# Last routed layer: four sets of expert weights on chip in place of two, the two further ones where the shared expert's parts stood

**Profiler page.** The page is one execution under the profiler, slowest core; times in us unless marked ns, Lnnn a source line. Parts: engine busy times, 40 slices in busy tenths (PEclk is TensorE's granted clock), DMA queues, the critical chain, the costliest instruction groups (busy, mean ns, idle before and its releaser), DMA issues. The chain is left out here.

```text
span 2418.0 us, 41045 instructions
## 1 busy us (share of the span) xinstructions
PE 2092.0 (87%) x14282; PEld 1593.9 (66%) x14283; DVE 1246.5 (52%) x2342; ACT 974.7 (40%) x1777; POOL 319.2 (13%) x360
## 2 busy tenths in 40 slices
PE   5999999998899596689999878689999994898964
PEld 4777777776788375456666656456777763788964
DVE  5555555555222456477777751257667664411102
ACT  3455554453332124266666622245555552110100
POOL 1111111111201000001000101111121113100002
PEclk9999999998999798699999988789999996999987
DMA  2400000003523600100000035411111103302232
GB/s 69 130 10 10 10 10 10 10 24 137 203 91 113 244 1 3 47 9 4 9 10 0 3 112 155 134 47 40 48 47 44 48 22 114 118 7 101 99 114 64
DMA packets 92719, 149.13 MB, mean 62 GB/s; under 512 B 11562, under 2 KB 68786, under 8 KB 88370
## 3 DMA queue, kind: packets, MB, share of 16 engines
q1 hardware_dynamic: 64984, 116.59, 14.4%
q10 hardware_dynamic: 23808, 20.98, 2.5%
q0 software_dynamic: 3840, 10.49, 1.4%
HBM read 103.33 MB, written 44.70 MB: 61 GB/s over the span
## 5 line engine op out<-in xcount | busy, mean ns | idle before, releaser
L709 PE MATMUL psum<-ident,L_prob 128*128 128x128 f32 x3136 | 426.6, 280 | 45.8 <-ACT L_probT L922 33.8
L709 PEld LDWEIGHTS psum<-ident,L_prob 128*128 128x128 f32 x3136 | 353.2, 142 | 159.6 <-ACT L_prob L860 81.0
L990 DVE TENSOR_REDUCE L_negmax<-psum 128x1 f32<-128x1024 f32 x256 | 301.6, 1220 | 259.8 <-PE psum L666 259.8
L860 ACT ACTIVATE L_prob<-psum,L_negmax 128x1024 f32<-128x1024 f32 x256 | 283.7, 1112 | 296.3 <-DVE L_negmax L990 296.3
L681 PE MATMUL psum<-L_probT,L_V 128*64 128x256 f32 (+2 forms) x3200 | 348.2, 389 | 0.0
L666 PE MATMUL psum<-L_K,L_Q 64*128 64x512 f32 (+1 forms) x2048 | 296.7, 419 | 15.2 <-ACT L_prob L860 7.8
L1138 DVE COPY L_probT<-psum 128x512 f32<-128x512 f32 x392 | 252.5, 685 | 68.0 <-PE psum L709 61.5
L681 PEld LDWEIGHTS psum<-L_probT,L_V 128*64 128x64 f32 (+2 forms) x3200 | 187.6, 131 | 131.5 <-issue 61.8
L922 ACT COPY L_probT<-psum 128x512 f32<-128x512 f32 x392 | 210.7, 585 | 135.7 <-PE psum L709 133.9
L666 PEld LDWEIGHTS psum<-L_K,L_Q 64*128 64x128 f32 (+1 forms) x2048 | 182.2, 188 | 78.8 <-issue 35.1
L860 ACT ACTIVATE L_prob<-L_prob,L_negmax 128x1024 f32<-128x1024 f32 x128 | 147.6, 1153 | 154.8 <-DVE L_negmax L1010 154.8
(11 more groups left out here) (348 smaller groups left out, 2744.4 us busy)
## 6 DMA issues: line engine op xcount, KB each, us to landing
L3f_up_sb<-in_L3f_up SPq DMA_DIRECT2D x8, 1888.0 KB
k_ahead<-ahead_stage ACTq DMA_DIRECT2D x32, 256.0 KB, 3.5
L0f_up_sb<-in_L0f_up SPq DMA_DIRECT2D x8, 1024.0 KB
v_ahead<-values_stage ACTq DMA_DIRECT2D x32, 256.0 KB, 2.8
L_k_raw<-k_ahead SPq DMA_DIRECT2D x16, 512.0 KB, 3.3
L_V<-v_ahead SPq DMA_DIRECT2D x16, 512.0 KB, 3.3
L3f_down_sb<-in_L3f_down SPq DMA_DIRECT2D x8, 944.0 KB
L_mraw<-in_L_mask SPq DMA_DIRECT2D x2, 2048.0 KB, 19.9
```

What stands on the lines that cost most here:

```text
L709: last = nc.tensor.transpose(TR[i][:, j * P:(j + 1) * P], prob[:, s % att.probs, kt * P:(kt + 1) * P], ident[:])
L860: nc.scalar.activation(prob[:, s % att.probs, :], src, ACT.Exp, bias=negmax[:, s:s + 1], accum_out=sums[:, s:s + 1]).then_inc(prob_ready, 1)
L990: nc.vector.tensor_reduce(negmax[:, s:s + 1], SPAN[s % 2], AX_X, ALU.max, negate=True).then_inc(max_ready, 1)
```

**Old kernel.**

| what | value |
|---|---|
| median of 3 runs (lowest, highest) | 2411.0 us (2406.76, 2411.3) |
| the profiled execution: its own time, its span in the trace | 2419.74 us, 2418.0 us |
| granted TensorE clock, mean share of full | 0.929 |
| TensorE busy over the span | 2092.0 us, 87% |
| HBM traffic over the span | 61 GB/s |
| weights of one expert in the last layer | 1888.0 KB up, 944.0 KB down |
| loads of one such pair in the whole layer | 8 of each |

**Reference program.**

```python
def _swiglu(x, gate_up, down):
    h = jnp.einsum('bsd,fd->bsf', x, gate_up)
    g, u = jnp.split(h, 2, axis=-1)
    return jnp.einsum('bsi,di->bsd', jax.nn.silu(g) * u, down)
x = hidden_states
out = _swiglu(x, shared_gate_up, shared_down)
logits = jnp.einsum('bsd,ed->bse', x, gate_weight)
probs = jax.nn.softmax(logits.astype(jnp.float32), axis=-1)
top_p, sel = jax.lax.top_k(probs, TOPK)
...
for e in range(E):
    y = _swiglu(x, experts_gate_up[e], experts_down[e])
    out = out + cw[..., e:e + 1] * y
```

**Modification.** The last routed layer gets two further sets of weights (`more=2`), four in all, and goes through its experts in groups of four. The two further sets lie at the upper end of the on-chip memory, where the shared expert's high and low parts stand until its stage ends; so they are loaded from the start of the routed stage, and the first two sets as before. The loads of expert e + 4 start when the last tile of expert e is stored. Each set has its own semaphore. With `more=0`, the two routed layers ahead of it issue the same operations as before.

```diff
--- before.py
+++ after.py
@@ -134,6 +134,9 @@
     with ctx:
         def sb(name, shape, dt=F32, where=ctx):
             return where.enter_context(nc.sbuf_tensor(name, shape, dt))
+
+        def sb_above(name, shape, dt, where):
+            return where.enter_context(nc.sbuf_tensor(name, shape, dt, side="right"))
         def sem(name):
             return ctx.enter_context(nc.semaphore(name))
@@ -1456,8 +1459,8 @@
         def split_weights(name, tiles, hid, mats, own, until_split):
-            up = [sb(name + "_up" + part, [P, tiles, KT, mats, hid], F32R, own) for part in ("_high", "_low")]
-            down = [sb(name + "_down" + part, [hid, tiles, D], F32R, own) for part in ("_high", "_low")]
+            up = [sb_above(name + "_up" + part, [P, tiles, KT, mats, hid], F32R, own) for part in ("_high", "_low")]
+            down = [sb_above(name + "_down" + part, [hid, tiles, D], F32R, own) for part in ("_high", "_low")]
             up_raw = sb(name + "_up_raw", [P, tiles, KT, mats, hid], F32, until_split)
             down_raw = sb(name + "_down_raw", [hid, tiles, D], F32, until_split)
             loaded = [shared(f"ff_loaded{i}") for i in range(2)]
@@ -1634,7 +1637,7 @@
         moved = {"scattered": 0, "gathered": [0, 0]}
         def routed_experts(name, kind, tiles, hid, choices, own_down=True, bo=False, shared_expert=None,
-                           kv=None):
+                           kv=None, more=0):
@@ -1653,12 +1656,15 @@
             loads = 1 + own_down + biased
             outer = ExitStack()
             with outer:
-                up = sb(name + "_up_sb", [P, 2, tiles, KT, mats, hid], F32, outer)
-                down = sb(name + "_down_sb", [hid, 2 if own_down else 1, tiles, D], F32, outer)
+                group = GROUP + more
+                up_sb = sb(name + "_up_sb", [P, GROUP, tiles, KT, mats, hid], F32, outer)
+                down_sb = sb(name + "_down_sb", [hid, GROUP if own_down else 1, tiles, D], F32, outer)
+                up = [up_sb[:, c] for c in range(GROUP)]
+                down = [down_sb[:, c] for c in range(GROUP if own_down else 1)]
                 b1 = sb(name + "_b1_sb", [hid, 2, tiles, mats], F32, outer) if biased else None
                 sorted_x = sb(name + "_sorted_x", [P, NT, D], F32, outer)
                 y = sorted_x
-                w_loaded = [shared(f"ex_w_loaded{c}") for c in range(2)]
+                w_loaded = [shared(f"ex_w_loaded{c}") for c in range(group)]
                 fixed_loaded = shared("ex_fixed_loaded")
                 scattered_before, gathered_before = moved["scattered"], moved["gathered"][:]
                 moved["scattered"] += 16 * choices * TT
@@ -1668,9 +1674,9 @@
                 def load_weights(sp, e, c):
-                    sp.dma_start(up[:, c], a[name + "_up"][e]).then_inc(w_loaded[c], 16)
+                    sp.dma_start(up[c], a[name + "_up"][e]).then_inc(w_loaded[c], 16)
                     if own_down:
-                        sp.dma_start(down[:, c], a[name + "_down"][e]).then_inc(w_loaded[c], 16)
+                        sp.dma_start(down[c], a[name + "_down"][e]).then_inc(w_loaded[c], 16)
                     if biased:
                         sp.dma_start(b1[:, c], a[name + "_b1"][e]).then_inc(w_loaded[c], 16)
@@ -1689,7 +1695,7 @@
                     if bo:
                         sp.dma_start(bo_sb[:], a[name + "_bo"].partition_broadcast(P)).then_inc(fixed_loaded, 16)
                     if not own_down:
-                        sp.dma_start(down[:, 0], a[name + "_wo"]).then_inc(fixed_loaded, 16)
+                        sp.dma_start(down[0], a[name + "_wo"]).then_inc(fixed_loaded, 16)
                     sp.wait_ge(scattered, scattered_before + 16 * choices * TT)
                     for i in range(parts):
                         sp.dma_start(sorted_x[:, i * TT:(i + 1) * TT, :],
@@ -1699,6 +1705,9 @@
                 bo_sb = sb(name + "_bo_sb", [P, D], F32, outer) if bo else None
                 if shared_expert:
                     shared_expert(scatter, load_sorted)
+                for c in range(more):
+                    up.append(sb_above(f"{name}_up_sb{c}", [P, tiles, KT, mats, hid], F32, outer)[:])
+                    down.append(sb_above(f"{name}_down_sb{c}", [hid, tiles, D], F32, outer)[:])
                 sortedT = sb(name + "_sortedT", [P, KT, NT * P], F32, outer)
                 if kv:
                     gathered_y = sortedT[:].rearrange("p k t -> p (k t)")[:, 0:choices * TT * D].rearrange(
@@ -1722,19 +1731,19 @@
                 def over_group(eng, e, before, body, after=None):
                     starts = [eng.value_load(tile_start[0:1, bass.ds(e + c, 1)], min_val=0, max_val=NT)
-                              for c in range(GROUP + 1)]
-                    for c in range(GROUP):
+                              for c in range(group + 1)]
+                    for c in range(group):
                         if before:
                             before(c)
                         with eng.Fori(starts[c], starts[c + 1]) as g:
-                            body(g, c % 2)
+                            body(g, c)
                         if after:
                             after(c)
                 def weights_loaded(eng, i):
                     def wait(c):
-                        eng.wait_ge(w_loaded[c % 2], i * (16 * loads * GROUP // 2) + 16 * loads * (c // 2 + 1))
+                        eng.wait_ge(w_loaded[c], i * (16 * loads) + 16 * loads)
                         eng.sem_inc(spare, 1)
                     return wait
@@ -1751,11 +1760,11 @@
                     if not shared_expert:
                         load_sorted(sp)
-                    with sp.Fori(0, E // GROUP - 1) as i:
-
-                        over_group(sp, GROUP * i, None, store,
-                                   lambda c: load_weights(sp, GROUP * i + (c + 2), c % 2))
-                    over_group(sp, E - GROUP, None, store)
+                    for c in range(GROUP, group):
+                        load_weights(sp, c, c)
+                    with sp.Fori(0, E // group - 1) as i:
+                        over_group(sp, group * i, None, store, lambda c: load_weights(sp, group * i + (c + group), c))
+                    over_group(sp, E - group, None, store)
                     if kv:
                         for i in range(STAGES):
                             sp.wait_ge(kv.stored[i], 16 * (kv.cuts[6] // STAGES))
@@ -1800,7 +1809,7 @@
                             for m in up_order:
                                 for t in range(half):
                                     for k in range(KT):
-                                        last = nc.tensor.matmul(dst[m][:, t, :], up[:, c, hf * half + t, k, m, :],
+                                        last = nc.tensor.matmul(dst[m][:, t, :], up[c][:, hf * half + t, k, m, :],
                                                                 sortedT[:, k, bass.ds(g * P, P)],
                                                                 start=(k == 0), stop=(k == KT - 1))
                                 last.then_inc(up_ready, 1)
@@ -1809,12 +1818,12 @@
                             pe.wait_ge(hidden_ready, 2 * g + (hf + 1))
                             for t in range(hf * half, hf * half + half):
                                 last = nc.tensor.matmul(bank[4][:, 0:D], hidden[:, t, :],
-                                                        down[:, c if own_down else 0, t, :],
+                                                        down[c if own_down else 0][:, t, :],
                                                         start=(t == 0), stop=(t == tiles - 1))
                         last.then_inc(down_ready, 1)
-                    with pe.Fori(0, E // GROUP) as i:
-                        over_group(pe, GROUP * i, weights_loaded(pe, i), tile)
+                    with pe.Fori(0, E // group) as i:
+                        over_group(pe, group * i, weights_loaded(pe, i), tile)
                     if kv:
                         kv.project(pe, kv.cuts[5], kv.cuts[6])
@@ -1845,8 +1854,8 @@
                             if kind != "silu":
                                 last.then_inc(hidden_ready if kind == "relu" else gate_ready, 1)
-                    with act.Fori(0, E // GROUP) as i:
-                        over_group(act, GROUP * i, weights_loaded(act, i) if biased else None, tile)
+                    with act.Fori(0, E // group) as i:
+                        over_group(act, group * i, weights_loaded(act, i) if biased else None, tile)
                     if kv:
                         kv.take(act, kv.cuts[5], kv.cuts[6])
@@ -1880,8 +1889,8 @@
                         nc.vector.tensor_copy(y[:, bass.ds(g, 1), :].rearrange("p a d -> p (a d)"),
                                               bank[4][:, 0:D]).then_inc(y_taken, 1)
-                    with dve.Fori(0, E // GROUP) as i:
```

(19 more changed lines are left out.)

**Estimate beforehand.** TensorE was taken as the limit in the last routed stage while weights are there. 37.3 us gained, less about 1.5 for register loads and code copies, left about 36: 2411 - 36 = 2375 us, range 2370 to 2384.

**Effect.** Change in run time: -0.95%.

| | before | changed |
|---|---|---|
| median of four runs each (lowest, highest) | 2411.15 us (2406.76, 2420.28) | 2387.86 us (2381.27, 2393.23) |
| ratio, with 95% interval | 1 | 0.9905 (0.9881 to 0.9929) |
| span of the profiled execution | 2418.0 us | 2389.0 us |
| routed stage of the last layer in the trace: first transpose to the end of the last tile | 258.9 us | 227.4 us |
| TensorE busy in that stage | 225.9 us | 219.8 us |

The kernel got faster by 23.3 us in the medians. The forecast was 36 us, 2375 us in all, with a range that ended at 2384.

What follows compares the result with a forecast made beforehand.

Steps and rivals of the forecast that it cites:

- All three stands go, with the three slow starts: Last layer's routed stage: four sets remove TensorE's three waits for weights, 28.4 us, and three slow tiles, about 9.4 us.
- The stage's sum, 37.3 us less: Last routed stage: one slow tile and nineteen of 10.46 us make 212.0 us, ending at 2348.4, not 2385.68.
- About 1.5 us for more register loads and two more copies of code: Cost set against the gain: register loads at a group's head and fetching two further code copies, about 1.5 us.
- 2411 less the gain: Whole kernel: the stage's gain of about 36 us carries over whole, 2411 - 36 = 2375 us.
- If TensorE were held to the slow level: Rival, last routed stage: slow clock adds 3.1 us per up part, 59 us, kernel about 2434; slower given 0.02.

**Why the prediction missed: right waits, a small term and a narrow range.**

**The main cause of the measured outcome.** With two sets of expert weights TensorE stood three times, 28.4 us in all, for loads of 27 to 30 us that were asked for only one expert ahead. With four sets it does not stand for weights at all, and the routed stage fell from 258.9 to 227.4 us, the kernel by 23.3 us in the medians, from 2411.15 to 2387.86. This is shown from both sides: with the longer group but two sets, the stage took 258.95 us and waited 28.1 us; with two sets and loads cut to a quarter, it waited for no weights and took 223.3 us.

**"All three stands go, with the three slow starts": right.** The tiles behind the stands had taken 10.14, 9.03 and 9.96 us in place of 6.99 and take 6.99 now, 8.2 us in all, where the forecast had estimated 9.4. No load lands late. The forecast called expert 7 the tightest, with at least four tiles or 42 us between its request and its use. Expert 6 has three tiles and not one: TensorE's reads of the starts, in the trace with the reads one by one in the last layer, stand at 2260.4, 2280.4, 2290.8 and 2322.1 us: two tiles, one tile and three tiles apart. So expert 7 is the last tile, and the changed kernel uses it at 2345.64 us, 65 us after the request at 2280.12.

**"The stage's sum, 37.3 us less": right as a ceiling.** It was worked out as one slow tile and nineteen at full speed, back to back. The pieces of the trace account for the difference: 37.3, less 1.5 at the entry of the loop, 0.4 for a first tile of 10.18 in place of 9.82 us, 2.3 at its one turn and 1.9 for the slow tile behind the turn (8.91 less 6.99), and 0.2 more for tiles that take 10.45 and not 10.46 us, make 31.4 of the 31.5 measured.

**"About 1.5 us for more register loads and two more copies of code": the step that failed.** The forecast took this off the 37.3 us. It was the author's estimate, and no run shows 1.5 us for the two together. In its place the runs showed about 6 us in the stage: 1.5 at the entry alone, 2.3 at the turn, and 1.9 for the slow tile behind it. Each engine reads the starts of all experts of a group at the group's head, and one read with its register operations takes TensorE's sequencer 0.75 to 0.78 us. Three reads at a turn are nearly hidden behind the last tile's matmuls (0.72 us show), five are not (2.27 us show), and at the entry two more cost 1.5 us. In two of three traces with the 2.2 us gap the granted clock was 0.81 in the tile behind it, 1.9 us more. The code was not at fault: with four copies kept and the starts read one by one the entry fell to 2.27 us, the gap at the turn vanished, the tile behind it took 7.22 us, and the stage took 221.1 us.

**"2411 less the gain": the second step that failed, with its range.** The stage's gain is 31.5 us, but the first four runs gave 23.3 and six more 24.1 in the medians, 27 by the ratio. Runs of one kernel lie within 12 us (2381 to 2393) in the first four of the changed kernel, within 20 in all ten of it and within 22 in the 38 of the kernel before. All ten runs of the changed kernel average 2384.7 us and the 38 of before 2411.6, 26.9 us apart, with a 95% uncertainty of about 4. (17 of the 38 were taken later, without the changed kernel; against the other 21 it is 25.7.) A further 0.6 us is behind the stage: the last store lands in 2.31 us in place of 1.68. So the 12.7 us between the forecast gain of 36 and the first 23.3 are 4.5 for the term that was too small, 0.6 for the store, about 4 that stay open, and about 4 by which the first four runs gave less than all runs together. A range of 9 us above the forecast had no room for these parts together; with the term right it would just have held the first median.

**What stays open.** About 4 us, 31.5 less 0.6 less 26.9, with an uncertainty as large. The placement in memory is not the reason: alone it measured a ratio of 1.000 (0.998 to 1.002). A small cost of the last layer's longer code outside its stage is neither shown nor excluded. The other kernels with four copies of the tile's code also gained less than their stage: with four copies and two sets the kernel measured 1.002 (1.0002 to 1.0038) at an unchanged stage, and with the reads one by one in the last layer it was 34 us below the one before (28 to 41) where the stage had gained 40.7. The kernel with two copies and quarter loads gained 38 us (31 to 46) where its stage gained 35.6. None of these differences is clearly larger than its uncertainty. The last store is a part of them: it lands in 2.31 to 2.53 us in the five traces with four copies and in 1.67 or 1.68 in the three with two; why is not shown. Ahead of the stage the traces show no such cost: it opened at 2116.7 to 2128.7 us in the four traces with four copies in this layer and the earlier layers as before, and at 2113.3 to 2126.8 in the three with two. It may be scatter alone.

**"If TensorE were held to the slow level": did not happen.** The granted clock was 0.98 over the changed stage and 0.93 over the one before. A busier engine had the higher clock: it was low behind the stands and not behind the work. In the kernel before it was 1.00 in the 20 us up to the first stand, 0.74 in the stand and 0.70 in the tile behind it, and 0.79 and 0.72 in the tiles behind the other two:

```profile
2193.00:2212.90 19.90, 19.35 (x146) 18.16 (x145) 3.60 (x6) 2.39 (x4) 0.00 (x0) 1.00 0.39 145
2212.90:2221.00 8.10, 0.00 (x0) 0.00 (x0) 0.02 (x1) 0.00 (x0) 0.00 (x0) 0.74 0.86 244
2221.00:2231.20 10.20, 10.11 (x65) 10.12 (x66) 0.69 (x1) 1.19 (x2) 0.00 (x0) 0.70 0.17 72
```

(Busy time in three stretches: the stretch and its length, then PE, PEld, DVE, ACT, POOL with counts, the granted clock as a share of full, the DMA share and GB/s.) The price of this rival, 3.1 us a tile and 59 in all, was too low. It was taken from the tile at 0.70, which is a mean of two levels of this trace: taken in half microseconds the granted clock was 0.50 from 2217.0 to 2227.0 us, and 1.00 from 2227.5 on. At 0.50 the tile's matmuls for gate and value started every 0.22 us (18 of them from 2221.1 to 2224.9), where at 1.00 they start every 0.109 (6.99 / 64). The time of a tile went with the clock (6.99 / 0.70 = 9.99 for 10.14, 6.99 / 0.81 = 8.63 for 8.91), so at 0.50 throughout a whole tile of 10.45 us would take twice as long, and nineteen some 199 us more, as an estimate.

How slow a start is differs between traces of one kernel: the stage's first tile took 10.18 and 9.93 us in two traces of the changed kernel, at a granted clock of 0.70 and 0.72, where a tile behind another takes 6.99 at 1.00. It took 10.15 and 7.24 us in two kernels that enter the loop alike, with 2.27 and 2.26 us of issue, at 0.70 and 1.00.

**What to carry to other kernels.**

Where work per buffer is uneven and known only at run time, take the smallest number of tiles that can lie between a request and its use, and compare it with the time one load takes: two sets fail at experts of one or two tiles, four leave at least 42 us for a load of 27 to 30. The deeper group also lengthened what stands at its head, from 3.03 to 4.52 us at the entry; read registers one by one, each ahead of its loop, where the reads hide behind matmuls (6 us of 37 here). And set the range by the scatter of the whole kernel, not by that of the stage: a stage known to 0.3 us sat in a kernel whose runs lie some 20 us apart.

Look also at what the load does with its time. In the kernel before, the load asked for at 2192.93 moved at 346 GB/s with a DMA share of 0.81 at first, and then at 66 with a share of 0.16 (14 of the 66 are a store of 128 KB); the last two columns show it:

```profile
2196.00:2200.00 4.00, 4.00 (x31) 3.80 (x30) 0.69 (x1) 0.60 (x1) 0.00 (x0) 1.00 0.81 346
2203.00:2212.00 9.00, 9.00 (x70) 8.58 (x69) 1.38 (x2) 1.19 (x2) 0.00 (x0) 1.00 0.16 66
```

A share of 0.16 is as much as two or three of 16 DMA engines busy throughout; how the work lay on the 16, the trace does not show. Some 20 us at about 52 GB/s are 1 MB, as an estimate, near the 944 KB of the way down's weights. Whether a load that keeps the share at 0.81 to its end would land early enough for two sets was not tried; it would be another way to this gain, without further sets or a longer group.

**What the runs showed of the hardware.**

- A start read from `tile_start` into a register took 297 to 312 ns on TensorE's sequencer at the entry and the turn of this stage (304 in the median of the changed kernel's 34, 537 the longest), and 0.75 to 0.78 us with the register operations around it. It was the same with and without 5.7 MB of weights in flight: 299 to 308 ns and 0.75 us at the entry, at 361 GB/s, and 297 to 312 ns and 0.78 us at the turn, with a DMA share of 0.00.
- A gap of TensorE of 2.2 us had a lower clock behind it in two traces (0.81 granted over the next tile, 8.91 us, in both) and not in a third (1.00, 7.24 us). In that third trace a stand of 3.56 us for weights had 7.24 us behind it too, at 1.00. So the length of the gap alone does not tell what follows. The five gaps of 0.71 to 0.73 us (one in the kernel before, three with quarter loads, one with the placement alone) had 7.24 us behind them every time, at a granted clock of 1.00: the 0.25 us above 6.99 are not the clock's.
- Four copies of a tile's code, some 80 matmuls each, showed no gap on TensorE beyond that of the reads, neither at the entry, while the weights of two experts were in flight (361 GB/s in the 5.2 us ahead of the first tile), nor at the turn.
- The load of one expert, 2832 KB, took 27 to 30 us (27.24 and 29.73 in the kernel before). In the first of these the mean share of the 16 DMA engines was 0.81 for only the first 7 us or so, then 0.14 to 0.16 until the next load was asked for, 21 us after it.
